# Graph layers: joint builds added from PSUM, and the last degrees of hop 1 counted ahead of the rows

## The diff under test

The joint builds' ScalarE copies go: VectorE adds each bank from PSUM, at the start of the same block of the next unit, and TensorE's reuse of the bank waits through VectorE. ScalarE's clears of `A` then follow one another. In phase 0's closing the last two tiles' clears of `acc` come after the tiles, and VectorE makes the last tile's scaled copy. In hop 1's last unit the degrees of all four blocks are counted into `psW[1]` before block 1's rows are waited for, added by VectorE ahead of the sums, and turned after block 1; tiles 22 and 23 move from behind the hop into that unit.

```diff
-REST_1 = 22
+LAST_DEGREES = 22
...
-    return lo, min(hi, REST_1) if f == 1 else hi
+    return lo, hi
...
+        def last_deg(b):
+
+            return psW[1][0:1, b * W:(b + 1) * W]
...
-                if u:
+                if u > JOINT_UNITS:
                     act.wait_ge(s_adda, adda_at(u - 1, b * BC + BC - 1))
...
-            clear_a(1)
-            evacuate(0, 0)
-            evacuate(0, 1)
-            clear_a(2)
-            evacuate(0, 2)
-            evacuate(0, 3)
-            clear_a(3)
+            for n in range(1, len(A_CLEARS)):
+                clear_a(n)
             round_loops(act, round_unit, ahead=round_opened)
-            for u in range(1, BUILD_UNITS):
+            for u in range(JOINT_UNITS, BUILD_UNITS):
...
-                if f == 0:
+                if f == 0 and m >= NT - 2:
+                    cleared.append(m)
+                elif f == 0:
                     nc.scalar.copy(acc[:, :, m * P:(m + 1) * P],
...
-                    closing = 0 < f < HOPS and a == NT - 1
-                    if closing:
+                    closing = f < HOPS and a == NT - 1
+                    if closing and f:
                         middle(f, t - 2)
...
+            for m in cleared:
+                nc.scalar.copy(acc[:, :, m * P:(m + 1) * P], zcol[:, 0:1].unsqueeze(2).to_broadcast([P, HALVES, P])
+                               ).then_inc(S[1]["clear"], 1)
...
+            def add_joint(u, b, ast):
+
+
+                dve.wait_ge(s_bld, built_at(u, b * BC))
+                dve.wait_ge(s_adda, adda_at(u, b * BC) - 1)
+                win = A[:, :, bass.ds(ast[b * BC], WA)]
+                vec.tensor_tensor(win, win, joint_bank(b).rearrange("p (q d) -> p q d", d=WA),
+                                  ALU.add).then_inc(s_adda, 1)
...
                 def build_add(k):
-                    if 0 < u <= BUILD_UNITS and (u > JOINT_UNITS or k % BC == 0):
+                    if JOINT_UNITS < u <= BUILD_UNITS:
                         add_build(u - 1, k, ast)
 
                 for b in range(UB):
                     c0 = b * BC
+                    if 0 < u <= JOINT_UNITS:
+                        add_joint(u - 1, b, joint_ast[0])
...
+                    if b == UB - 1 and u < JOINT_UNITS:
+                        joint_ast[0] = starts(atab, u * UC + UC, UC, ND)
...
+            joint_ast[0] = starts(atab, UC, UC, ND)
             for u in range(1, COUNT_UNITS):
                 first_unit(u)
...
                     if closed and step == NT:
+                        if f == 0:
+                            k = (NT - 1) % 4
+                            dve.wait_ge(s["nrm"], NT)
+                            v("ts", vv[:, k, :], xp[:, k, :], norm[:, 0, NT - 1:NT], None, ALU.mult)
+                            remainder(f, NT - 2)
...
+                    ahead = f == 1 and isinstance(q, int) and q == HOP_UNITS - 1
+                    if ahead:
+                        dve.wait_ge(s_degp, 1)
+                        for b in range(UB):
+                            dve.wait_ge(r["degs"], q * UB + UB + b)
+                            win = indeg[:, bass.ds(gst[b], W)]
+                            vec.tensor_tensor(win, win, last_deg(b), ALU.add).then_inc(r["degs"], 1)
...
-                            if f == 1:
+                            if f == 1 and not ahead:
...
+                        if f == 1 and i == HOP_UNITS - 1 and not pair:
+                            tail_steps(tails_at(f, i, (0,)))
+                            scale(len(SCALED) - 1)
+                            tail_steps(tails_at(f, i, (1,)))
+                        else:
+                            tail_steps(tails_at(f, i, range(split, UB) if pair else range(split)))
...
-                if f == 1:
-                    scale(len(SCALED) - 1)
-                tail_steps(range(REST_1 if f == 1 else REST, NT + 3))
+                tail_steps(range(REST, NT + 3))
...
-                        elif joint:
-                            pe.wait_ge(s_evac, built_at(u - 1, b * BC))
-                        elif b < 2 and u == JOINT_UNITS:
-                            pe.wait_ge(s_evac, built_at(u - 1, (b + 2) * BC))
+                        elif u == JOINT_UNITS and b < 2:
+                            pe.wait_ge(s_adda, adda_at(u - 1, (b + 2) * BC))
...
+                    ahead = f == 1 and isinstance(q, int) and q == HOP_UNITS - 1
+                    if ahead and b == 1:
+                        pe.wait_ge(r["hot"], e * 2 + 2)
+                        pe.wait_ge(r["degs"], q * UB + UB)
+                        degree_pair(psW[1][0:1, 0:2 * W], 0)
+                        degree_pair(psW[1][0:1, 2 * W:4 * W], 2).then_inc(s_degp, 1)
                     pe.wait_ge(r["landed"][n % ROW_BLOCKS], landed)
...
+                        if f == 1 and i == HOP_UNITS - 1 and b == 1:
+                            pe.wait_ge(s["degs"], HOP_UNITS * UB + UB)
+                            turn(len(SCALED) - 1)
...
                 pe.wait_ge(s["added"], HOP_UNITS * UB + UB)
-                if f == 1:
-                    pe.wait_ge(s["degs"], HOP_UNITS * UB + UB)
-                    turn(len(SCALED) - 1)
-                for t in range(REST_1 if f == 1 else REST, NT):
+                for t in range(REST, NT):
```

More of the change, by code:

```diff
@@ L81 @@
 assert DEGREES[6] == (0, DENSE_TILES)
-SCALED = [*DEGREES.values(), (REST_1, NT)]
+SCALED = [*DEGREES.values(), (LAST_DEGREES, NT)]
 PADU = 2
@@ L172, in gnn_program @@
         thr = sb("thr", [P, 2], F32)
-        diag_rows = sb("diag_rows", [P, ND // P], F32)[0:ND // P, :]
+        diag_rows = sb("diag_rows", [P, DENSE_TILES], F32)[0:DENSE_TILES, :]
         iotm = sb("iotm", [P, MN], F16)
@@ L299, in share_degs @@
             return share_bank(f, b // 2)[0:1, 2 * HALVES * W:2 * HALVES * W + 2 * W]
+        def last_deg(b):
+            return psW[1][0:1, b * W:(b + 1) * W]
+        s_degp = sem("s_degp")
         s_turned = sem("s_turned")
@@ L492, in _ @@
                     sp.wait_ge(s["degs"], UB)
-                    sp.dma_start(deg_rows, ring[0:1, 0:ND].rearrange("o (t d) -> o t d", d=P)).then_inc(s_turned, 16)
+                    sp.dma_start(deg_rows, ring[0:1, 0:DENSE_TILES * P].rearrange("o (t d) -> o t d", d=P)).then_inc(s_turned, 16)
                 slots = res if last else xin
@@ L678, in _ @@
             act.wait_ge(s_norm, 1)
+            cleared = []
             def middle(f, m):
@@ L711, in tail @@
                                              scale=scale).then_inc(s["vhi"], 1)
-                    if not last and 0 <= t - 2 < NT and not closing:
+                    if not last and 0 <= t - 2 < NT and not (closing and f):
                         middle(f, t - 2)
             tail(0, range(NT + 2))
+            for m in cleared:
+                nc.scalar.copy(acc[:, :, m * P:(m + 1) * P], zcol[:, 0:1].unsqueeze(2).to_broadcast([P, HALVES, P])
+                               ).then_inc(S[1]["clear"], 1)
             act.wait_ge(s_path, 1)
@@ L941, in add_gather @@
                 vec.tensor_tensor(win, win, share(0, b)[:, :, 0:n], ALU.add).then_inc(S[0]["added"], 1)
+            def add_joint(u, b, ast):
[4 more added lines that the diff above has]
+                                  ALU.add).then_inc(s_adda, 1)
             def add_build(u, k, ast):
-                dve.wait_ge(s_evac, built_at(u, k))
+                dve.wait_ge(s_evac, built_at(u, k) - built_at(JOINT_UNITS - 1, UC - 1))
                 dve.wait_ge(s_adda, adda_at(u, k) - 1)
@@ L966, in weights @@
                                          edge_tab[:, u, WT, k:k + 1], ALU.is_equal, ALU.mult)
+            joint_ast = [None]
             def first_unit(u):
@@ L999, in first_unit @@
                         continue
+                    if b == UB - 1 and u < JOINT_UNITS:
+                        joint_ast[0] = starts(atab, u * UC + UC, UC, ND)
                     if b == 0:
                         gst = starts(gtab, u * UB, UB, NPAD)
-                        ast = starts(atab, u * UC, UC, ND) if u <= BUILD_UNITS else None
+                        ast = starts(atab, u * UC, UC, ND) if JOINT_UNITS < u <= BUILD_UNITS else None
                         add_gather(u - 1, 0, gst)
@@ L1047, in round_open @@
                     dve.wait_ge(s_adda, len(A_CLEARS))
+                    dve.wait_ge(S[0]["done"], UB)
                     dve.sem_inc(ROUND["added"], 1)
@@ L1120, in tail @@
                     t = step
-                    closed = 0 < f < HOPS and t >= NT - 1
-                    if closed and t == NT - 1:
+                    closed = f < HOPS and t >= NT - 1
+                    if closed and f and t == NT - 1:
                         remainder(f, t - 2)
@@ L1168, in tail @@
                         vec.bn_aggr(mv[:, k, :], bst[:, k, :]).then_inc(s["var"], 1)
-                    if not last and 0 <= step - 2 < NT and not closed:
+                    if not last and 0 <= step - 2 < NT and (not closed or f == 0 and step == NT - 1):
```

(25 more changed lines are left out.)

## The computation

```python
# layer 0
hw = jnp.matmul(h, W)
msg = hw[src] * sym_norm[:, None]
agg = jax.ops.segment_sum(msg, dst, num_segments=n_nodes)
return jax.nn.relu(agg + b)
...
# layer 1, K_HOP = 3
out_norm = jnp.clip(out_deg, 1.0, None) ** (-0.5)
in_norm = jnp.clip(in_deg, 1.0, None) ** (-0.5)
for i in range(k_hop):
    h = h * out_norm[:, None]
    h = jax.ops.segment_sum(h[src], dst, num_segments=N)
    h = h * in_norm[:, None]
    h = h @ W[i] + b[i]
    if i < k_hop - 1:
        h = jax.nn.relu(h)
...
x = _layernorm(x + _L0_gnn_ref(x, edge_weight, L0_gnn_W, L0_gnn_b, src, dst), axis=-1)
x = _layernorm(x + _L1_gnn_ref(x, L1_gnn_W, L1_gnn_b, src, dst), axis=-1)
```

## Baseline

| what | us |
|---|---|
| median of 3 runs (1026.65 to 1027.55) | 1027.35 |
| the profiled execution's own time | 1026.85 |
| its span in the trace | 1025.0 |
| TensorE busy | 914.2 |
| GpSimd busy | 746.4 |
| VectorE busy | 627.0 |
| ScalarE busy | 228.4 |

### One profiled run, no edit

The page is one execution under the profiler, slowest core; times in us unless marked ns, Lnnn a source line. Parts: engine busy times, 40 slices in busy tenths (PEclk is TensorE's granted clock), DMA queues, the critical chain, the costliest instruction groups (busy, mean ns, idle before and its releaser), DMA issues.

```text
span 1025.0 us, 18783 instructions
## 1 busy us (share of the span) xinstructions
PE 914.2 (89%) x6315; PEld 636.2 (62%) x6315; DVE 627.0 (61%) x2548; ACT 228.4 (22%) x516; POOL 746.4 (73%) x774
## 2 busy tenths in 40 slices
PE   4699999999999998978889999979999968999985
PEld 3699987777777777755644455654445654544653
DVE  8899887778888884688662224662122473222487
ACT  7422221123333320224330002341000252000011
POOL 7677777777777777777727777765777776777774
PEclk9999999999999999999799999989999999999999
DMA  5333333333333333467655555764555686555676
GB/s 160 94 101 102 103 99 97 98 99 103 103 102 105 99 103 105 145 185 220 197 178 158 159 157 166 203 187 145 158 159 156 189 241 195 158 158 160 195 231 190
DMA packets 68670, 152.84 MB, mean 149 GB/s; under 512 B 14896, under 2 KB 38694, under 8 KB 68568
## 3 DMA queue, kind: packets, MB, share of 16 engines
q0 software_dynamic: 41616, 121.49, 42.3%
q1 hardware_dynamic: 26952, 30.09, 8.9%
HBM read 130.29 MB, written 21.22 MB: 148 GB/s over the span
## 4 chain that ended last, share of the span: by engine, by line
PE 34%; POOL 32%; issue 12%; DVE 10%; DMA 10%; ACT 1%; DVEq 1%; ACTq 0%
POOL rows L559 20%; POOL rows L594 12%; PE psW L1532 8%; DMA rows<-hp_d,src 8%; PE psG L1351 5%; PE psW L1351 5%; PE psA L1432 5%; PE psA L1383 3%; PE psA L1532 3%; PE psH L1506 2%; PE psG L1506 2%; DMA rows<-x_in,src 1%; DVE bst L1161 1%; DMA hp_d<-hp 1%; DVE hp L1111 1%
## 5 line engine op out<-in xcount | busy, mean ns | idle before, releaser
L559 POOL DMA_INDIRECT rows<-x_in,src x391 | 389.3, 996 | 122.2 <-issue 114.2
L594 POOL DMA_INDIRECT rows<-hp_d,src x357 | 343.5, 962 | 135.9 <-issue 99.6
L1532 PE MATMUL psA<-A,hp 128*128 128x512 bf16 x900 | 208.5, 379 | 0.0
L1351 PEld LDWEIGHTS psW<-W,rows 128*128 128x128 f32 x780 | 165.8, 305 | 56.2 <-DMA rows<-x_in,src 28.8
L1351 PEld LDWEIGHTS psG<-W,rows 128*128 128x128 f32 x784 | 166.9, 305 | 51.7 <-DMA rows<-x_in,src 30.9
L1351 PE MATMUL psW<-W,rows 128*128 128x32 f32 (+1 forms) x780 | 164.9, 374 | 21.2 <-issue 8.2
L1351 PE MATMUL psG<-W,rows 128*128 128x32 f32 (+1 forms) x784 | 166.3, 374 | 15.7 <-DMA rows<-x_in,src 13.6
L638 ACT CAST hp<-psA 128x400 bf16<-128x400 f32 x200 | 92.5, 494 | 257.2 <-PE psA L1383 241.2
L1532 PEld LDWEIGHTS psA<-A,hp 128*128 128x128 bf16 x900 | 82.2, 98 | 86.5 <-issue 0.4
L1432 PE MATMUL psA<-W,acc 128*128 128x256 f32 x396 | 112.6, 413 | 11.2 <-DVE ring L1145 4.3
L1258 DVE TENSOR_TENSOR acc<-acc,psG 128x128 f32 x90 | 25.9, 288 | 155.6 <-PE psG L1506 144.8
(11 more groups left out here) (169 smaller groups left out, 851.0 us busy)
## 6 DMA issues: line engine op xcount, KB each, us to landing
hp_d<-hp SPq DMA_DIRECT2D x75, 192.0 KB, 3.0
rows<-x_in,src POOLq DMA_INDIRECT x391, 2.9
rows<-hp_d,src POOLq DMA_INDIRECT x357
x_d<-ring SPq DMA_DIRECT2D x25, 128.0 KB, 2.5
ring<-x_d SPq DMA_DIRECT2D x25, 128.0 KB, 3.8
ring<-x_in SPq DMA_DIRECT2D x24, 128.0 KB, 3.5
out<-ring SPq DMA_DIRECT2D x24, 128.0 KB, 3.8
W<-w_in SPq DMA_DIRECT2D x1, 768.0 KB, 5.2
```

Source lines behind the costliest of these rows:

```text
L559: pool.indirect_dma_start(row_slot(p, k), None, x, bass.IndirectOffsetOnAxis(ap=src[:, u * UC + k:u * UC + k + 1], axis=0)).then_inc(S[0][ ...
L594: pool.indirect_dma_start(rows[:, row_of(n, k), :], None, hp_d[(f - 1) % 2], bass.IndirectOffsetOnAxis(ap=column, axis=0)).then_inc(r["lan ...
L1351: last = mm(share(0, b)[:, h, 0:width], row_slot(p, k)[:, h * P:(h + 1) * P], hot_w[p][:, k, 0:width], start=k == slots[0], stop=k == slot ...
L1532: last = mm(psD(g, h), hp[:, t, part, h * P:(h + 1) * P], A[:, t, g * GC:(g + 1) * GC], start=t == 0 and part == 0, stop=t == NT - 1 and p ...
```

## Measured

Change in run time: -0.82%.

The changed kernel takes 1020.16 us, the median of 6 runs (1015.93 to 1023.87), against 1027.79 us for the kernel before, run beside it (6 runs, 1026.65 to 1029.83). The ratio is 0.9918, with a 95% interval of 0.9901 to 0.9934: some 8.4 us, or 0.8%, faster (the two medians lie 7.6 us apart). The profiled execution of the changed kernel is the slowest of its six, 1023.87 us with a span of 1022.0 us, so its trace shows only 3.0 us of the gain in span. The stages have to be read one by one.

A forecast was written before the change was run, and what follows sets the result against it. GpSimd's gather stream was taken to bound the joint builds and the end of phase 0. The terms +1.2 - 1 - 0.8 - 2.8 summed to -3.4 us, giving 1024.0 us, likely 1021.0 to 1027.4.

The forecast's parts named there:

- What bounds phase 0: Joint units of phase 0: GpSimd's gathers set the pace, 10.2 us per unit; VectorE with longer adds, some 9.3 us, fits.
- The way to the other side: Joint units: VectorE becomes pacer at 10.6 us per unit; twenty lose 8 us, about 1031 us; any slower result 0.11.
- The start: Unit 1's first block: register loads and a joint add ahead of its one-hots on VectorE add 1.2 us.
- The gathers' lengthening: Joint units: if the all-bfloat16 adds make a few nearby gathers longer, removing those adds gives back 1 us.
- Phase 0's closing: End of phase 0: deferring ScalarE's clear and moving its scaled copy to VectorE takes off 0.8 us.
- Hop 1's closing: End of hop 1: only one tile's linear work follows the last add; 2.8 us of 6.6 us come off.

## Looking back

### Why the prediction was right or wrong

The main cause of the measured 8.4 us (0.7 to 1.0%) is that GpSimd's row gathers of phase 0, which set that phase's pace, became shorter once VectorE's joint adds read their second operand from PSUM at their new place. In the profiled executions the stream from the gathers' resuming to the last one fell from 475.32 to 468.87 us, 6.45 us. With the joint builds changed alone it was 471.12 us, 4.2 us shorter, and with everything but them changed it was 475.15 us. The second cause is hop 1's closing, 3.1 us. Against them stands a start 1.18 us later. With 0.3 us from phase 0's closing that makes -6.45 - 3.1 - 0.3 + 1.18 = -8.7 us, or -6.4 us with the stream of the joint builds alone, where 6.8 to 10.2 us were measured. The sum leaves out the stretches in which the clock fell, so it is no full account of any one execution.

**What bounds phase 0: right, but not by its sum.** The prediction said that GpSimd's issue of gathers bounds it, that a VectorE unit with the longer adds would take some 9.3 us, and that this fits under GpSimd's 10.2 us. The adds took 0.56 us (0.6 predicted), and after its stall at the start GpSimd issued through the joint units with pauses of no more than 0.31 us. The way to the other side, VectorE as the pacer at 1031 us, did not come about. But the 9.3 us are VectorE's 50.2 of 55 us taken on 10.2 us, before anything is added; with nearly 1 us more, the same sum gives 10.3 us, which does not fit. It held because VectorE went through its units faster than GpSimd: from 45 to 100 us it made 26 adds, 6.5 units, before the change, 7.7 us of work each, and 25 adds in 53.60 us after it, 8.6 us a unit.

**The start: right.** 1.2 us were charged for the register loads and the add ahead of unit 1's first one-hots; the gathers resumed 1.18 us later, and 1.17 us later with the joint builds changed alone.

**The gathers' lengthening: the step that failed.** The prediction saw that a few gathers near the all-bfloat16 adds were longer, and gave 1 us for it. It was 6.45 us, and 4.2 us with the joint builds changed alone. The term was mis-sized, and its picture was too narrow as well. A gather is lengthened by what VectorE does as it begins: before the change 14 of 141 gathers in the joint units began under an add of two SBUF operands and lost 0.36 us each on average, 5.0 us together. Of these, 12 met the 50-column comparison of two SBUF operands right behind the add, and both count. 19 began under other comparisons of two SBUF operands and lost 0.18 us each, and 22 under the 400-wide float16 one-hots, 0.09 us each. After the change 43 of 146 began under the add from PSUM and lost nothing, and fewer under the others (12 and 15). So the add not only ceased to do harm; the gathers' starts also shifted to stand less often beside the other harmful instructions. Both parts are needed: with the second operand in SBUF as bfloat16, in the same place, the gathers were busy 389.7 us, as long as the 389.3 us before; with a float32 SBUF operand, of the same place and length, 386.6 us; with the PSUM add in the old place 387.4 us; with both changes 382.8 us. ScalarE's copies had little or no part: put back as dead work, they left the gathers at 383.6 us and the ratio at 0.9914.

This is the contention that the Trainium skill describes in "SBUF — State Buffer", section "Who interferes with whom": a VectorE instruction with two SBUF inputs contends with a GpSimd instruction that reads SBUF, one with at most one SBUF input outside the 2-port modes (those that use both of VectorE's port pairs) does not, and the second to come waits. The traces agree: five gathers that began under a float32 add of two SBUF operands lost what was left of it (0.07 to 0.37 us), and 43 under the PSUM add 0.00 us. The same section of the Trainium skill tells of a probe in which a `tensor_tensor`, the kind of these adds, did not stall a DMA; here such adds lengthened GpSimd's issue of gathers, and the measurement decides. That the wait is for a shared port is the Trainium skill's account; the runs show only who is beside whom.

**Phase 0's closing: too large.** 0.8 us were taken off for the deferred clear and VectorE's copy of the last tile. From the last tile's bias add to hop 1's first gather it went from 7.85 to 7.53 us, 0.3 us. The step that failed is the clear: the prediction took off both the clear (0.40 us) and the scaled copy (0.51 us) that stood ahead of the last high part. The change defers the clears of the last two tiles, which already came behind that part; the one ahead of it belongs to an earlier tile and stayed, 3.14 us behind the bias add as before. So only the copy went: the last high part came 0.41 us earlier, and 0.3 us of that reached the first gather.

**Hop 1's closing: right, in part by luck.** 2.8 us were forecast, as the turn and two tiles would leave the end but stand between the last gather blocks. Hop 1 went from 169.4 and 169.9 us (two kernels without it) to a mean of 166.6 us (six with it), 3.1 us. But the turn and linear work of the kernel before, 6.6 us, ran in part at a low clock (0.57 granted from 688 to 694 us): its twelve matmuls took 5.18 us, where after the change four took 1.13 us. How much of the 3.1 us is the new order and how much the clock was not separated.

**The sum and the range.** The sum of -3.4 us put the time at 1024.0 us. With the gathers at -6.45 in place of -1 it would have been -8.9 us and near 1018.5 us. The time of 1020.16 us lies under the low end of 1021.0 us; no way was priced in which the gathers gained several us.

One thing is left open: why executions of one kernel scatter as they do, and whether the new closings have a part in where TensorE's clock falls. Executions of the changed kernel ran from 1015.93 to 1023.87 us. In the profiled one, the slowest, TensorE's granted clock fell to 0.62 at 500 to 510 us and 0.63 at 850 to 860 us, and the stages around them lost 2.7 and 3.3 us on the kernel before. In all six profiled kernels with the new closings the clock was low for a time behind phase 0's last gather, in the two without them it was not; what decides where the dips come was not tried.

### What to carry to other kernels

Where an engine that issues gathers sets the pace, ask of each VectorE instruction not only how long it is but where its operands lie and whether it runs when a gather starts: here an add 0.2 us longer, but read from PSUM and at another place, shortened the gather stream by 4.2 to 6.5 us. A tally of "what ran beside the start of the long ones" can be made from the trace of before, and would have put 5.0 of the 11.0 us of excess with the old adds and the comparisons behind them; how the other starts shift afterwards it does not tell. Moving work into a wait (the degrees ahead of the rows) pays where the wait is real, and then the move's own cost between the last blocks has to be counted. And before a forecast takes an instruction off a chain, look whether the edit moves that one or only its like for other tiles.

### What the runs showed of the hardware

- An indirect gather of 0.945 us that began under a float32 add of two SBUF operands took longer by what was left of that add, less 0.13 us (five gathers, 0.07 to 0.37 us); one that began under an add of one SBUF and one PSUM operand took 0.00 us more (43 gathers), although that add is as long, 0.56 us. Under the bfloat16 add of two SBUF operands, mostly with a comparison of two SBUF operands right behind it, it was 0.36 us on average (14 gathers).
- One-hots of 400 columns from float16 to bfloat16 in SBUF cost a gather 0.08 to 0.12 us on average in all eight kernels (15 to 44 gathers each); those of 128 columns mostly cost it 0.03 us or less.
- VectorE waits too: with the float32 SBUF add the 128-wide one-hots averaged 285 ns, against 252 ns after the change, and all 38 that took over 0.30 us ended within 0.03 us behind the end of a gather.
